# Scale search of a block quantiser: block sums moved from VectorE to TensorE, differences from TensorE to VectorE

### Which function is being tuned?

```python
for s in SHRINKS:                     # np.linspace(0.4, 1.0, 16)
    scale = base * s                  # base = max(|block|) / 15
    deq = jnp.clip(jnp.round(wb / scale), -QMAX, QMAX) * scale
    err = jnp.sum((deq - wb) ** 2, axis=-1, keepdims=True)
    upd = err < best_err
    best_err = jnp.where(upd, err, best_err)
    best_scale = jnp.where(upd, scale, best_scale)
```

### Which lines change?

The tile is scaled on VectorE as before, but then turned: TensorE transposes it in eight pieces of 128x128, and ScalarE copies them to `ss_unit`, so that the 64 values of a block lie along the partitions. VectorE forms the difference in one pass from the rounded tile and the exact one. ScalarE squares it in place, 1024 columns at once. TensorE sums the blocks with a 0/1 matrix, four f32 matmuls of 256 columns into four groups of 32 rows, and keeps adding the 16 shrinks of a tile in one bank; at a tile's end ScalarE copies the sums out and TensorE turns them back for the choice. The f16 halves, the copies by DMA that stacked them and the constants for them are gone, and the search uses banks 6 and 7 of PSUM throughout (4 to 7 before, until the latent attention). `BY_POOL` is empty, so no difference is made by GpSimd.

```diff
-    ADD, SQUARE, SUM = 1, 2, 4
+    DIFFER, SQUARE, SUM = 1, 2, 5
     SLOTS = STEPS + SUM
     RING = 6
-    ERRORS = 5
+    ERRORS = 7
     UNITS = 2
-
-    def __init__(self, nc, st, weights, scales, ident, psum, banks):
+    ROWS = 32
+    BANK_PAIR = (6, 7)
+    BY_POOL = ()
...
-        self.halves = st.sbuf("ss_halves", [P, 2, GL], F16)
-        self.stack = st.sbuf("ss_stack", [P, self.UNITS, 2, GL], F16)
-        self.add = st.sbuf("ss_add", [P, SHRINKS, P], BF16)
-        self.minus = st.sbuf("ss_minus", [P, ROWS], F16)
+        self.pick = st.sbuf("ss_pick", [P, SHRINKS, self.ROWS])
+        self.sums = st.sbuf("ss_sums", [P, GL // 4])
...
+    def differ(self, dve, n):
+
+        g, s = self.tile_and_shrink(n)
+        dve.wait_ge(self.rounds, n + 1)
+        wait(dve, self.summed, n - self.ERRORS + 1)
+        self.nc.vector.scalar_tensor_tensor(self.error[:, n % self.ERRORS, :], self.below[:, n % self.RING, :],
+                                            float(FIRST + s), self.unit[:, g % self.UNITS, :],
+                                            ALU.mult, ALU.add).then_inc(self.differed[0], 1)
+
+    def turn_unit(self, pe, g, half, bank):
+
+        nc = self.nc
+        pe.wait_ge(self.scaled, g + 1)
+        if half:
+            pe.wait_ge(self.unit_ready, 2 * g + 1)
+        else:
+            wait(pe, self.sums_copied, g - 1)
+        for q in range(4):
+            at = half * 512 + q * P
+            last = nc.tensor.transpose(self.psum[:, bank, q * P:(q + 1) * P], self.wt[:, g % 2, at:at + P],
+                                       self.ident[:])
+        last.then_inc(self.turned, 1)
+
+    def turn_sums(self, pe, g):
+        pe.wait_ge(self.sums_copied, g + 1)
+        pe.wait_ge(self.unit_ready, 2 * min(g + 3, self.GROUPS))
+        for k in range(2):
+            last = self.nc.tensor.transpose(self.psum[:, self.bank(g), k * P:(k + 1) * P],
+                                            self.sums[:, k * P:(k + 1) * P], self.ident[:])
+        last.then_inc(self.sums_turned, 1)
+
+    def bank(self, g):
+
+        return self.BANK_PAIR[g % 2]
+
+    def sum_place(self, g, rows=slice(0, P)):
+        return self.psum[rows, self.bank(g), 0:self.GL // 4]
...
     def pe_slot(self, pe, i):
-        nc, n = self.nc, i - self.ADD
+        g, at = i // SHRINKS, i % SHRINKS
+        if at == 7 and g + 1 < self.GROUPS:
+            self.turn_unit(pe, g + 1, 0, self.bank(g + 1))
+        if at == 10 and g + 1 < self.GROUPS:
+            self.turn_unit(pe, g + 1, 1, self.bank(g + 1))
+        if at == 13 and 1 <= g <= self.GROUPS:
+            self.turn_sums(pe, g - 1)
+        n = i - self.SUM
         if not 0 <= n < self.STEPS:
             return
         g, s = self.tile_and_shrink(n)
         if n == 0:
-            pe.wait_ge(self.consts, 1)
-            pe.wait_ge(self.minus_ready, 1)
-        pe.wait_ge(self.stacked, 64 * (g + 1))
-        pe.wait_ge(self.rounds, n + 1)
-        for k in range(2):
-            at = slice(k * 512, (k + 1) * 512)
-            u = 2 * n + k
-            bank = self.bank_of[u] = self.banks[u % len(self.banks)]
-            acc = self.psum[:, bank, :]
-            if bank in self.users:
-                pe.wait_ge(self.squared, self.users[bank] + 1)
-            self.users[bank] = u
-            half = lambda row: slice(row * ROWS, (row + 1) * ROWS)
-            for row in range(2):
-                nc.tensor.matmul(acc[half(row), :], self.minus[:], self.stack[:, g % self.UNITS, row, at],
-                                 start=True, stop=False)
-            for row in range(2):
-                last = nc.tensor.matmul(acc[half(row), :], self.add[:, s, half(row)],
-                                        self.below[:, n % self.RING, at].bitcast(F8), start=False, stop=True)
-            last.then_inc(self.differed, 1)
+            pe.wait_ge(self.consts, 3)
+        if s == 0:
+            wait(pe, self.chosen, g - 1)
+            pe.wait_ge(self.unit_ready, 2 * (g + 1))
+        pe.wait_ge(self.squared, n + 1)
+        columns = self.error[:, n % self.ERRORS, :].rearrange("p (k q n) -> p q k n", k=2, q=4)
+        for q in range(4):
+            last = self.nc.tensor.matmul(
+                self.sum_place(g, slice(q * self.ROWS, (q + 1) * self.ROWS)),
+                self.pick[:, s, :], columns[:, q], start=(s == 0), stop=(s == SHRINKS - 1))
+        last.then_inc(self.summed, 1)
...
-    def take_high(self, act, g):
-        act.wait_ge(self.unit_ready, g + 1)
-        self.nc.scalar.activation(self.halves[:, 0, :], self.unit[:, g % self.UNITS, :],
-                                  ACT.Copy).then_inc(self.high_ready, 1)
-
-    def stack_part(self, act, part, g):
-
-        act.wait_ge((self.high_ready, self.low_ready)[part], g + 1)
-        for row in range(2):
-            act.dma_start(self.stack[part * ROWS:(part + 1) * ROWS, g % self.UNITS, row, :],
-                          self.halves[row * ROWS:(row + 1) * ROWS, part, :]).then_inc(self.stacked, 16)
-
-    def start_act(self, act):
-        self.take_absolute(act, 0)
-        self.take_absolute(act, 1)
-        self.take_high(act, 0)
-        self.stack_part(act, 0, 0)
-        self.stack_part(act, 1, 0)
+    def copy_unit(self, act, g, half, bank):
+
+        act.wait_ge(self.turned, 2 * g + half + 1)
+        self.wait_differences(act, (g - 1) * SHRINKS - 1)
+        self.nc.scalar.activation(self.unit[:, g % self.UNITS, half * 512:(half + 1) * 512], self.psum[:, bank, :],
+                                  ACT.Copy).then_inc(self.unit_ready, 1)
+
+    def copy_sums(self, act, g):
+        act.wait_ge(self.summed, (g + 1) * SHRINKS)
+        wait(act, self.sums_turned, g)
+        self.nc.scalar.activation(self.sums[:], self.sum_place(g),
+                                  ACT.Copy).then_inc(self.sums_copied, 1)
 
     def act_slot(self, act, i):
         g, at = i // SHRINKS, i % SHRINKS
         if at == 2 and 1 <= g < self.GROUPS - 1:
             self.take_absolute(act, g + 1)
-        if at == 6 and g + 1 < self.GROUPS:
-            self.take_high(act, g + 1)
-        if at == 7 and g + 1 < self.GROUPS:
-            self.stack_part(act, 0, g + 1)
-        if at == 10 and g + 1 < self.GROUPS:
-            self.stack_part(act, 1, g + 1)
+        if at == 6 and 1 <= g <= self.GROUPS:
+            self.copy_sums(act, g - 1)
+        if at == 8 and g + 1 < self.GROUPS:
+            self.copy_unit(act, g + 1, 0, self.bank(g + 1))
+        if at == 11 and g + 1 < self.GROUPS:
+            self.copy_unit(act, g + 1, 1, self.bank(g + 1))
         n = i - self.SQUARE
         if not 0 <= n < self.STEPS:
             return
-        wait(act, self.summed, n - self.ERRORS + 1)
-        for k in range(2):
-            act.wait_ge(self.differed, 2 * n + k + 1)
-            self.nc.scalar.activation(self.error[:, n % self.ERRORS, k * 512:(k + 1) * 512],
-                                      self.psum[:, self.bank_of[2 * n + k], :],
-                                      ACT.Square, bias=QMAX * (FIRST + n % SHRINKS)).then_inc(self.squared, 1)
+        self.wait_difference(act, n)
+        error = self.error[:, n % self.ERRORS, :]
+        self.nc.scalar.activation(error, error, ACT.Square,
+                                  bias=-QMAX * (FIRST + n % SHRINKS)).then_inc(self.squared, 1)
...
-        nc.vector.tensor_tensor(self.blocks(self.unit[:, g % self.UNITS, :]), wt,
-                                self.runit[:].unsqueeze(2).broadcast_to([P, self.GB, BLOCK]),
-                                ALU.mult).then_inc(self.unit_ready, 1)
-
-    def take_low(self, dve, g):
-        dve.wait_ge(self.high_ready, g + 1)
-        self.nc.vector.tensor_tensor(self.halves[:, 1, :], self.unit[:, g % self.UNITS, :], self.halves[:, 0, :],
-                                     ALU.subtract).then_inc(self.low_ready, 1)
...
     def dve_slot(self, dve, i):
-        nc = self.nc
-        n = i - self.SUM
-        if 0 <= n < self.STEPS:
-            g, s = self.tile_and_shrink(n)
-            dve.wait_ge(self.squared, 2 * n + 2)
-            nc.vector.tensor_reduce(self.errors[:, g % 2, :, s],
-                                    self.blocks(self.error[:, n % self.ERRORS, :]),
-                                    AX.X, ALU.add).then_inc(self.summed, 1)
+        n = i - self.DIFFER
+        if 0 <= n < self.STEPS and not self.of_pool(n):
+            self.differ(dve, n)
         g, at = i // SHRINKS, i % SHRINKS
         if at == 4 and g + 1 < self.GROUPS:
             self.build_unit(dve, g + 1)
-        if at == 7 and g + 1 < self.GROUPS:
-            self.take_low(dve, g + 1)
-        if at == 12 and 1 <= g <= self.GROUPS:
+        if at == 15 and 1 <= g <= self.GROUPS:
             self.choose(dve, g - 1)
...
-        chain.done(nc.vector.tensor_reduce(best, errors, AX.X, ALU.min))
-        chain.done(nc.vector.tensor_tensor(errors, errors, wide(best.unsqueeze(2)), ALU.is_gt))
+            dve.wait_ge(self.consts, 3)
```

(132 more changed lines are left out.)

1 line of the change is left out of this document (removed).

### What did one profiled run look like?

One profiled execution on the slowest core, in us unless ns is written; L12 is line 12 of the kernel. 1 busy time (PEld: TensorE's weight loads), 2 busy tenths in 40 slices (PEclk: granted clock), 3 DMA queues, 4 the chain that ended last, 5 costly groups with the idle time before them and its releaser, 6 DMA issues. The chain is left out here.

```text
span 1278.6 us, 15688 instructions; the slowest of 8 cores (1263.8 to 1278.6 us)
## 1 busy us (share of the span) xinstructions
PE 902.0 (71%) x5224; PEld 444.7 (35%) x5224; DVE 916.4 (72%) x1512; ACT 666.0 (52%) x1252; POOL 399.6 (31%) x377
## 2 busy tenths in 40 slices
PE   1777779787345567775798757778775686867957
PEld 0233334333112122221353223344443463326624
DVE  4547783577588489998978668987877796755750
ACT  2567543464457256663668645563465432864521
POOL 3511120121355045441745252410000004962800
PEclk9678786889577788887899988999887897898969
DMA  8100000000443111111871010001130001433500
GB/s 220 46 6 1 26 9 1 26 9 26 139 135 121 27 40 34 34 34 34 270 241 33 1 58 17 2 1 66 53 144 22 1 1 60 155 92 111 157 9 17
DMA packets 27105, 79.14 MB, mean 62 GB/s; under 512 B 4593, under 2 KB 6258, under 8 KB 23058
## 3 DMA queue, kind: packets, MB, share of 16 engines
q1 hardware_dynamic: 20610, 67.38, 16.5%
q10 hardware_dynamic: 6416, 10.76, 3.3%
HBM read 69.20 MB, written 0.52 MB: 55 GB/s over the span
## 5 line engine op out<-in xcount | busy, mean ns | idle before, releaser
L288 POOL TENSOR_SCALAR ss_below<-ss_unit 128x1024 uint8<-128x1024 f32 x256 | 285.3, 1115 | 506.3 <-PE psum L314 428.9
L311 PE MATMUL psum<-ss_stack,ss_minus 128*64 128x512 f16 x1024 | 241.3, 432 | 147.6 <-ACT ss_error L358 115.9
L394 DVE TENSOR_REDUCE ss_errors<-ss_error 128x16 f32<-128x1024 f32 x256 | 299.0, 1211 | 41.4 <-ACT ss_error L358 36.9
L358 ACT ACTIVATE ss_error<-psum 128x512 f32<-128x512 f32 x512 | 272.7, 612 | 69.3 <-PE psum L314 41.1
L314 PE MATMUL psum<-ss_below,ss_add 128*64 128x512 fp8e4 x1024 | 238.6, 425 | 0.0
L311 PEld LDWEIGHTS psum<-ss_stack,ss_minus 128*64 128x64 f16 x1024 | 70.8, 117 | 311.1 <-issue 244.5
L314 PEld LDWEIGHTS psum<-ss_below,ss_add 128*64 128x64 bf16 x1024 | 74.6, 120 | 29.6 <-issue 17.7
L2218 POOL CAST gq_ident<-ident 128x128 f16<-128x128 f32 x1 | 0.3, 289 | 228.2 <-POOLq L64 228.2
L769 PE MATMUL psum<-gat_probs_t,gat_feat 128*64 128x512 f32 (+1 forms) x128 | 53.8, 572 | 13.0 <-ACT gat_sum_t L853 13.0
L925 DVE COPY gat_probs_t<-psum 128x512 f32<-128x512 f32 (+1 forms) x32 | 17.7, 552 | 52.3 <-PE psum L757 52.3
L1769 DVE MAX8 th_top<-th_work 128x8 f32<-128x512 f32 x80 | 54.8, 685 | 0.1
(11 more groups left out here) (441 smaller groups left out, 1858.6 us busy)
## 6 DMA issues: line engine op xcount, KB each, us to landing
ss_w<-in_w_quantised SPq DMA_DIRECT2D x16, 512.0 KB, 4.2
ss_stack<-ss_halves ACTq DMA_DIRECT2D x64, 128.0 KB, 2.8
bf_whole<-in_d_w SPq DMA_DIRECT2D x4, 1024.0 KB, 7.5
le_store<-in_d_w SPq DMA_DIRECT2D x4, 1024.0 KB
lw_wq<-in_Wq SPq DMA_DIRECT2D x4, 1024.0 KB, 8.4
out_weights<-in_Wo SPq DMA_DIRECT2D x4, 1024.0 KB, 6.2
ss_w<-in_w_quantised SPq DMA_DIRECT2D x4, 1024.0 KB, 4.9
ss_unit<-in_w_quantised SPq DMA_DIRECT2D x4, 1024.0 KB, 5.9
```

The source lines that it names most:

```text
L288: self.nc.gpsimd.tensor_scalar(self.below[:, n % self.RING, :], self.unit[:, g % self.UNITS, :], -1.0 / (FIRST + s), QMAX, ALU.mult, ALU.a ...
L311: nc.tensor.matmul(acc[half(row), :], self.minus[:], self.stack[:, g % self.UNITS, row, at], start=True, stop=False)
L358: self.nc.scalar.activation(self.error[:, n % self.ERRORS, k * 512:(k + 1) * 512], self.psum[:, self.bank_of[2 * n + k], :], ACT.Square, b ...
L394: nc.vector.tensor_reduce(self.errors[:, g % 2, :, s], self.blocks(self.error[:, n % self.ERRORS, :]), AX.X, ALU.add).then_inc(self.summed, 1)
```

### How long did it take before?

| | |
|---|---|
| time, median of 3 runs | 1283.41 us (1280.76 to 1286.62) |
| profiled execution, span | 1278.6 us (cores: 1263.8 to 1278.6 us) |
| busy, TensorE (PE) | 902.0 us, 71% |
| busy, VectorE (DVE) | 916.4 us, 72% |
| busy, ScalarE (ACT) | 666.0 us, 52% |
| busy, GpSimd (POOL) | 399.6 us, 31% |

### Did it help?

The edit cost 3.3% of the run time.

The changed kernel took 1324.18 us (1321.41 to 1328.83, 4 runs) against 1285.01 us of the kernel before on the same chip: a ratio of 1.0329, 95% interval 1.0289 to 1.037. It is slower by 3.3%, and lies outside the range of 1160 to 1258 us. Ratios in this document, with their intervals, are estimated from the fast runs of both kernels, so they differ a little from the quotient of two medians (here 1.0305).

A forecast was written before the change was run, and what follows sets the result against it. Until about 880 us TensorE and VectorE were taken to share the bound, VectorE becoming it after the change. Savings of 30 us (graph attention), 15 (broadcast), 12 (latent weights) and 13 (latent attention) made 70 off: 1213 us, range 1160 to 1258.

The forecast's parts named there:

- I put it at 1.35 us, 36 us more in all.: VectorE's new two-input pass in the scale search: 1.35 us each, 36 us more in all, against about 21 us for low halves.
- TensorE thus sheds about 1.2 us a step, 310 us.: Scale search: TensorE's matmuls fall from 1.87 to 0.63 us a step, 310 us shed, some 30 us back for turns.
- The half that concerned the new matmuls: TensorE's four f32 products of 256 columns, eight overlapping records at 0.08 us each: 0.63 us a step.
- VectorE's load barely changes, so it becomes the bound.: Scale search: 36 us more for passes against about 21 us less; only part of TensorE's relief reaches the end.
- 70 us off.: Whole kernel: 30 us graph attention, 15 broadcast network, 12 latent weights, 13 latent attention, giving 1213 us.
- The slower side: VectorE nearly the whole path, passes 1.5 us beside GpSimd: 0.29 us by 256 less 21 adds 53 us, 1336; chance 0.08.

### Why was the prediction wrong?

**The main cause.** The change gives VectorE a pass with two inputs in SBUF in each of 256 steps, while GpSimd reads SBUF too to round the next step, and the two hold each other up. The pass takes 1203 ns alone and had a mean of 1588 ns; the rounding takes 1044 ns alone and went from a mean of 1115 to 1633 ns. Of the 256 passes 137 began while no rounding ran and took 1203 to 1227 ns; the 119 that began during one had a mean of 2012 ns. With the pass written as a reduction with one input, of the same length alone (the multiplication and the exact tile left out), and all else of the change left in, the kernel took 1236.92 us, 3.7% under the kernel before. With the two inputs it took 1324.18 us, 3.3% over. The second input costs 0.0702 of the time before (1.0329 less 0.9627), some 90 us. The other way round it is the same: the kernel before with a two-input pass in place of its block sum, and nothing else changed, took 1366.06 us, 7.0% more.

The Trainium skill says in "SBUF — State Buffer", section "Who interferes with whom", that a VectorE instruction with two inputs in SBUF contends with a GpSimd instruction that reads SBUF, and that a reduction never does. The traces agree on both: 1588 ns against 1210 ns beside the same rounding. By the summary of that page the one that comes second is blocked until the first is through; here a pass and a rounding together had a period of 1.98 us, somewhat less than the 2.25 us of the two lone lengths, so the measurement has a small overlap that the rule has not; and a rounding of 128 columns that takes 297 ns alone had a median of 1136 ns.

**"I put it at 1.35 us, 36 us more in all."** This is the step that failed first. The prediction priced a two-input pass beside a busy GpSimd. The mechanism was seen, and mis-sized: the pass took 1.59 us, and VectorE was busy 394.3 us in it against 299.0 in the reduction, 95 us more. The price was set between half the time of a lone pass of 2048 columns, 1.15 us, and a mean of 1454 ns of 16 passes over 1024 columns. A lone pass of 1024 columns took 1.20 us, so the first was a little low. The second was a mixture of free passes (1.23 us, the median) and held-up ones (up to 1.97 us), as the view of that line in the kernel before shows (least, median and greatest ns):

```profile
L372 DVE TENSOR_TENSOR ss_unit<-ss_w,ss_runit x16: 1224/1227/1971, 12.9 to 774.6; 128x1024 f32<-128x1024 f32 x16
```

How often a pass meets a rounding is no property of the pass: once a step had both, every busy stretch became a series of meetings.

**GpSimd's side was left out.** The contention was priced for VectorE alone. The rounding's busy time rose from 285.3 to 418.0 us. What that cost by itself was not separated.

**"TensorE thus sheds about 1.2 us a step, 310 us."** This was wrong by a lot. The two groups of matmuls, 241.3 and 238.6 us, were added to 1.87 us a step, but they overlapped: with every moment counted once, the trace has them busy for 316 us together, 1.23 us a step. The timeline of the kernel before shows one step, in which the groups L311 and L314 run over each other, from 705.44 to 706.50 us:

```profile
705.44 0.41 PE L311 MATMUL psum<-ss_stack,ss_minus 128*64 128x512 f16 x2
705.68 0.38 PE L314 MATMUL psum<-ss_below,ss_add 128*64 128x512 fp8e4 x2
705.90 0.38 PE L311 MATMUL psum<-ss_stack,ss_minus 128*64 128x512 f16 x2
706.12 0.38 PE L314 MATMUL psum<-ss_below,ss_add 128*64 128x512 fp8e4 x2
```

and the timeline of the kernel after one step of the sums, 0.64 us:

```profile
494.33 0.64 PE L377 MATMUL psum<-ss_error,ss_pick 128*32 128x256 f32 x8
```

So a step shed some 0.4 us, and over the whole run, at a lower granted clock, TensorE's busy time fell from 902.0 to 869.8 us, turns included: 32 us, not 280. The half that concerned the new matmuls was closer: 0.63 us a step was forecast, and it was 197.6 us over 256 steps, 0.77 us.

**"VectorE's load barely changes, so it becomes the bound."** The first half failed: by the forecast it grew by 15 us, and it grew by 69.4 us, from 916.4 to 985.8. The second half was right and decided the matter, though in the broadcast stage VectorE led before too, with 260.5 us busy against TensorE's 208.1. There the time was VectorE's busy time plus 55 to 64 us in four kernels: 260.5 of 324 us before, 314.8 of 371 after, 328.9 of 384 with the two-input pass in the kernel before, 245.5 of 308 with the one-input reduction in the changed one. In the four other kernels that were run it was plus 48 to 76 us. The forecast had 15 us off this stage, and it took 46.9 us more.

**"70 us off."** Without the contention the rest of the change was worth 3.7%, some 48 us, so the benefit was also put too high by nearly half. By stage the forecast had 30 us off the graph attention, 12 off the latent weights, 13 off the latent attention and 15 off the broadcast network, without a working for any of them; the first three came to 5.5 us off, 3.5 us more and 5.5 us off. What of the 48 us is TensorE's, what is that of the low halves that VectorE no longer forms (21.5 us of its busy time) and what that of waits between the engines was not separated. Turning the tiles costs little, some 10 us by the medians and not clear of the noise: without the turns the changed kernel took 1310.07 us, a ratio of 1.025 against 1.0329, with intervals that overlap.

**The slower side.** The named way, 1.5 us a pass on VectorE's path and 1336 us, was the right mechanism and 12 us from the time. The closeness is partly luck: with the 95 us that the pass really added, less the same 21 us, its sum would have given 1357 us, and what the rest of the change gave back, some 48 us, is not in it. It had a chance of 0.08. What should have raised it was in the rows of before: the window with VectorE at 59.90 of 64 us, in which GpSimd was busy for 32.57 us.

**TensorE's clock.** Its mean granted clock fell from 0.848 to 0.775 in the profiled executions. It isn't the main cause: with the one-input reduction it was 0.80, also lower than before, and the kernel was faster than before. In the broadcast stage the clock and the time do not go together: 0.79 and 324 us before, 0.64 and 371 us after, 0.76 and 384 us with the two-input pass in the kernel before, 0.71 and 308 us with the one-input reduction in the changed one. What the lower clock costs by itself was not separated.

### What carries over to other kernels?

A pass of VectorE is priced by what else reads SBUF while it runs: replacing a one-input reduction by a two-input pass of the same lone length cost 7% of this kernel, because GpSimd ran a reading pass in every step. Take the least and greatest durations of such a form, not its mean, estimate how many passes will begin while the other engine reads, and price both engines. And before busy times of two groups on one engine are added, look at the timeline: records that overlap count in both.

### What did the hardware show that was not expected?

- A short instruction of GpSimd isn't cheap beside a two-input pass of VectorE. A rounding of 128 columns took 297 ns alone and had a median of 1136 ns in the changed kernel, as those that began during a pass ended 0.16 us after it; in the kernel before, beside the reductions, its median was 298 ns.
- The comparison in the choice of the shrink, two inputs over 256 columns, took 424 to 1082 ns with both inputs in SBUF, and 424 to 425 ns with one of them in PSUM, though 14 of those 16 began during a rounding.
- A multiplication and addition with constants, uint8 in and f32 out, took 672 ns for 1024 columns at the least, where the reduction and the two-input pass took 1.2 us; and it held GpSimd up as well (a mean of 1269 ns for the rounding). The Trainium skill, in "VectorE: DVE Perf Modes", section "Mode 2×_2P — use both read ports for one tensor", has operations such as `tensor_scalar`, with a single tensor as input, use both read ports for two results a cycle. The 672 ns, little more than half of the 1.2 us, fit that.
- Four f32 matmuls of 256 columns into four groups of 32 rows, eight records, took 0.64 us in the timeline: records of about 0.49 us as a mean that ran side by side.
